# Expert rows asked for five tiles ahead, two rows to a piece, constants in two loads, first expert loads in attention's last batch

## The chip, the cores and the metric

The kernel runs on one core of one Trainium2 chip. The metric is the device time of one execution in microseconds (us). TensorE multiplies matrices, VectorE, ScalarE and GpSimd (POOL) do the elementwise work, SyncE (SP) issues nearly all DMA transfers from one queue in program order, and GpSimd issues the indirect ones, which scatter rows to computed places.

## The reference

The input x is 16 batches of 512 tokens of 128 numbers. Its layer norm feeds a linear attention and a mixture of experts, and all three are added. What matters of it:

```
xn  = layernorm(x)
q,k = lrpe(silu(xn@Wq)), lrpe(silu(xn@Wk)); v = xn@Wv        # 16 heads of 8
att = ((q k^T) * tril) v @ Wo * sigmoid(xn@G1@G2); att = layernorm(att)*gamma + beta
topw, sel = top_k(xn@Wg, 3); topw = softmax(topw)            # 12 experts
ffn = sum over the 3 of topw * (gelu(xn@Wup[e] + bup[e]) @ Wdown[e] + bdown[e])
out = x + att + ffn
```

## The kernel before, in words

There are three stages and a tail.

**Stage A** normalises the 16 batches, transposes them, computes the router's logits and picks three experts for each token. VectorE runs group(i), which takes the statistics of batch i, aggregates those of batch i-1 and hands the variance of batch i-2 to GpSimd (L906, L907), which raises it to the power -1/2 (L462). Between the groups VectorE computes the rotary angles step by step (angles(i), L947); ahead of the first step it waits for all constants and theta (L1108, L1109) and casts two of the constants (L1111). TensorE's first matmul multiplies the two factors of the gate (L570), and ScalarE copies it (L762).

**Attention** goes chunk by chunk, four chunks of 128 tokens a batch. v of a chunk is stored to memory (keep_v, L326) and read back in four transfers as a block-diagonal mask copy (load_vmask, L332), which the chunk's output matmuls (L673, L678) wait for. ScalarE's copy_vg (L810, L811) makes v. In SyncE's queue the last batch runs load_vmask of chunk c+1, then keep_v of chunk c+2. Meanwhile GpSimd scatters a copy of each token's row, with its weight and result address, to its place in the list sorted by expert (rows_sorted, 130 numbers = 520 bytes a row).

**The expert stage** runs over tiles of the sorted rows: 90 tiles of two blocks of 128 rows, and 23 tiles of one block. A ring of RING = 6 slots holds rows (ring_x), results (ring_y) and one expert's weights (ring_w, 578 KB). A round n is six tiles (n, j); j = 0 to 4 have two blocks, j = 5 has one, and a last round has five tiles of one block. TensorE's iteration j of stage_c (L745) transposes the rows of the tile two ahead (rows_T, L709), runs the up matmuls of the tile one ahead (L720), and the down matmuls of its own (L731). VectorE copies the transposed rows, adds the bias (add_bias, L1206) and multiplies by the weight (L1211). GpSimd scatters the result rows, one indirect DMA a block (L544). SyncE asks for the next rows of a slot (load_rows, L402 or L404) once the scatters of that slot's previous tile have landed (y_stored), and for the slot's next weights (load_expert, L385) once the previous tile has been biased. In its queue, iteration j of round n issues the rows of the tile ROWS_AHEAD = 4 ahead and then the weights of tile (n+1, j). At the start of most rounds it also loads a batch of x again (load_res, L409), 256 KB, for finishing the attention output in VectorE's spare time. Ahead of the stage, after attention's last transfer, SyncE loads the weights of tiles 0 and 1, the rows of tiles 0 to 3, and the weights of tiles 2 to 5 (L392 to L414). The last chunk's output projection (L738) comes after the transposes of the first two tiles; from it follow the last attention statistics on VectorE, and one power operation of GpSimd over all of them (L535, its instruction at L462), ahead of GpSimd's first scatter of results.

**The tail** reads the three result rows of each token back and adds them to x and the attention output.

## Time and profile before

| | |
|---|---|
| median of the runs (3) | 838.13 us (837.52 to 845.26) |
| the profiled execution, its own time | 839.01 us |
| its span, first to last instruction | 837.2 us |
| granted TensorE clock, mean | 0.944 |
| busy: TensorE matmul, VectorE, ScalarE, GpSimd | 732.7, 467.1, 369.5, 480.3 us |
| DMA moved | 151.39 MB, mean 181 GB/s |

Times in the views count from the span's start. A line such as L709 is a line of the kernel; PE is TensorE, DVE VectorE, ACT ScalarE, POOL GpSimd, SPq the queue of SyncE. "e_banks<-cst,route_buf" says what an instruction writes and reads; x4 says that four alike are merged. In square brackets stands how long the engine was idle before, and what ended that. Matmul ends are modelled, starts are measured.

### The profile page before, as it was taken

Reading aid. Unit: us, or ns where it says so; the run is one execution under the profiler, and the core shown is the slowest. Engines: PE = TensorE matmul, PEld = TensorE weight load, DVE = VectorE, ACT = ScalarE, POOL = GpSimd, SP = SyncE. Lnnn points to the kernel's source line nnn. Section 1 sums busy time; section 2 is a strip of 40 time slices with the busy share of each in tenths; the row PEclk is TensorE's granted clock in tenths of the full one; section 3 lists DMA queues with packets and bytes.
Section 4 is the critical chain, followed back from the end, with each engine's and each line's share of the span. In section 5 each row is a group of like instructions: output and inputs, shape, how many; then the busy total and the mean of one; then the engine's idle time right before and its main releaser. Section 6 shows DMA issues by size and latency. Waiting matters only on the chain.

```text
span 837.2 us, 30407 instructions
## 1 busy us (share of the span) xinstructions
PE 732.7 (88%) x10905; PEld 672.2 (80%) x10905; DVE 467.1 (56%) x1385; ACT 369.5 (44%) x991; POOL 480.3 (57%) x586
## 2 busy tenths in 40 slices
PE   4994999999999999979899999999999999999400
PEld 3883888988899888868898998998889989989400
DVE  6968566666676666753344444444344444443286
ACT  4773454554455445533344444443444444444200
POOL 5423777787768777507565555555555555555400
PEclk9966899999999999988999999999999999999855
DMA  7531333333333333335777777877777878777499
GB/s 219 176 104 35 101 90 91 99 84 91 95 89 76 97 93 98 85 104 211 244 244 233 242 241 235 241 241 233 233 247 229 265 224 256 244 243 232 136 378 355
DMA packets 149859, 151.39 MB, mean 181 GB/s; under 512 B 50560, under 2 KB 126608, under 8 KB 149824
## 3 DMA queue, kind: packets, MB, share of 16 engines
q1 hardware_dynamic: 136896, 123.78, 49.8%
q0 software_dynamic: 12928, 27.17, 9.1%
q8 instruction: 18, 0.29, 0.2%
q14 instruction: 17, 0.14, 0.1%
HBM read 111.15 MB, written 39.73 MB: 180 GB/s over the span
## 4 chain that ended last, share of the span: by engine, by line
PE 43%; DMA 28%; SPq 9%; issue 7%; DVE 6%; POOL 4%; ACT 1%; POOLq 0%; DVEq 0%; ACTq 0%
PE bank L731 9%; DMA y_rows<-route_buf 9%; DMA route_buf<-rows_sorted 8%; DMA kept_v<-v_sb 6%; SPq L332 5%; PE bank L720 5%; PE e_banks L607 5%; PE e_banks L720 5%; PE bank L592 4%; DMA big<-y_rows 4%; PE bank L678 3%; PE bank L597 2%; PE bank L685 2%; PE bank L673 2%; PE e_banks L709 2%
## 5 line engine op out<-in xcount | busy, mean ns | idle before, releaser
L544 POOL DMA_INDIRECT y_rows<-route_buf x203 | 198.4, 978 | 59.1 <-issue 59.0
L531 POOL DMA_INDIRECT rows_sorted<-big,pos_slot x192 | 188.9, 984 | 61.3 <-issue 60.5
L731 PEld LDWEIGHTS bank<-ring_w_all,energy_sb 128*128 128x128 f32 x1624 | 197.2, 192 | 4.7
L731 PE MATMUL bank<-ring_w_all,energy_sb 128*128 128x128 f32 x1624 | 199.6, 275 | 0.0
L1206 DVE TENSOR_TENSOR route_buf<-bank,ring_w_all 128x256 f32<-128x256 f32 (+1 forms) x113 | 44.9, 398 | 213.8 <-PE bank L731 213.8
L879 ACT ACTIVATE energy_sb<-e_banks,ring_w_all 128x256 f32<-128x256 f32 (+1 forms) x228 | 93.8, 465 | 131.4 <-PE e_banks L720 130.2
L1074 DVE TENSOR_TENSOR energy_sb<-e_banks,cst 128x640 f32<-128x640 f32 x128 | 99.6, 820 | 55.5 <-PE e_banks L607 54.3
L879 ACT ACTIVATE energy_sb<-bank,ring_w_all 128x256 f32<-128x256 f32 (+1 forms) x224 | 83.0, 433 | 101.6 <-PE bank L720 100.8
L720 PE MATMUL e_banks<-silu,ring_w_all 128*128 128x256 f32 (+1 forms) x456 | 107.4, 379 | 0.0
L542 POOL TENSOR_TENSOR turn<-cst 128x1 f32 (+1 forms) x113 | 35.0, 310 | 103.9 <-DVE route_buf L1211 103.4
L720 PE MATMUL bank<-silu,ring_w_all 128*128 128x256 f32 (+1 forms) x448 | 89.9, 344 | 0.0
L720 PEld LDWEIGHTS e_banks<-silu,ring_w_all 128*128 128x128 f32 x456 | 81.8, 193 | 8.9
L607 PE MATMUL e_banks<-roped,km 32*64 32x32 f32 (+3 forms) x4096 | 72.2, 252 | 10.9 <-DVE energy_sb L1074 9.4
L607 PEld LDWEIGHTS e_banks<-roped,km 32*64 32x64 f32 x4096 | 63.5, 133 | 20.5 <-DVE energy_sb L1074 9.6
L720 PEld LDWEIGHTS bank<-silu,ring_w_all 128*128 128x128 f32 x448 | 71.3, 191 | 5.9
L592 PE MATMUL bank<-xt,wqk 128*128 128x128 f32 x512 | 72.5, 287 | 0.6 <-ACT silu L794 0.5
L592 PEld LDWEIGHTS bank<-xt,wqk 128*128 128x128 f32 x512 | 65.0, 199 | 1.3 <-ACT silu L794 0.6
L709 PE MATMUL e_banks<-cst,route_buf 128*128 128x128 f32 x203 | 43.0, 286 | 21.6 <-DMA route_buf<-rows_sorted 21.1
L801 ACT ACTIVATE km<-roped,cst 128x256 f32<-128x256 f32 x128 | 58.2, 506 | 0.0
L1211 DVE TENSOR_SCALAR route_buf<-route_buf 128x128 f32<-128x128 f32 x203 | 53.8, 303 | 4.0
L1068 DVE COPY silu<-e_banks 128x256 f32<-128x256 f32 (+1 forms) x113 | 44.3, 392 | 18.6 <-PE e_banks L709 16.7
L678 PE MATMUL bank<-energy_sb,vmask 128*32 128x128 f32 (+3 forms) x2048 | 51.9, 243 | 0.7 <-DMA vmask<-kept_v 0.7
(130 smaller groups left out, 891.6 us busy)
## 6 DMA issues: line engine op xcount, KB each, us to landing
ring_w_all<-experts SPq DMA_DIRECT2D x113, 578.0 KB, 4.1
big<-y_rows SPq DMA_DIRECT2D x16, 768.0 KB, 8.2
route_buf<-rows_sorted SPq DMA_DIRECT2D x90, 130.0 KB, 3.6
ring_w_all<-x SPq DMA_DIRECT2D x16, 256.0 KB, 3.0
kept_T<-ring_w_all SPq DMA_DIRECT2D x16, 256.0 KB, 2.1
xt<-kept_T SPq DMA_DIRECT2D x64, 64.0 KB
kept_v<-v_sb SPq DMA_DIRECT2D x64, 64.0 KB
vmask<-kept_v SPq DMA_DIRECT2D x256, 16.0 KB
```

The lines of the kernel that those rows point to most:

```text
L531: pool.indirect_dma_start(rows_sorted, bass.IndirectOffsetOnAxis(pos_slot[:, k, t:t + 1], 0), big_rows[:, t, :], None).then_inc(scattered, 16)
L544: pool.indirect_dma_start(y_rows, bass.IndirectOffsetOnAxis(ring_x[j][:, c, D:D + 1].bitcast(U32), 0), ring_y[j][:, c, :], None).then_inc( ...
L592: mm = pe.matmul(QK_BANK[:, i * P:(i + 1) * P], wqk[:, i, :], xt[c][:], start=True, stop=True)
L607: mm = pe.matmul(bank[g][64 * a:64 * a + 64, span(j)], km[c % 2][rows, a, j, :, :].rearrange("p x m -> p (x m)"), roped[c][rows, 2 * a, KW ...
L678: mm = pe.matmul(O_BANK[32 * g:32 * g + 32, KW * j:P], vmask[c][:, j, g:D:G], energy_of(c % 2)[:, g, span(j)], start=(c == 0 and j == 0), ...
L709: mm = pe.transpose(bank[j % 2][:, c * P:(c + 1) * P], ring_x[j][:, c, 0:D], const("ident"))
L720: mm = pe.matmul(bank[2 + 2 * (j % 2) + f // 2][:, (f % 2) * MT:(f % 2) * MT + width], ring_w[j][:, f * P:(f + 1) * P], xT[j % 2][:, 0:wid ...
L731: mm = pe.matmul(bank[6 + j % 2][:, c * D:(c + 1) * D], hid[j % 2][:, f, c * P:(c + 1) * P], ring_w[j][:, W_DOWN + f * D:W_DOWN + (f + 1) ...
L801: op = act.activation(km[c % 2][:, :, :, x, :], roped[c][:, 1:4:2, :].rearrange("p a (j m) -> p a j m", m=KW), ACT.Copy, scale=const("pair ...
L879: op = act.activation(hid[j % 2][:, f, 0:width], bank[2 + 2 * (j % 2) + f // 2][:, (f % 2) * MT:(f % 2) * MT + width], ACT.Gelu, bias=ring ...
L1074: dve.tensor_tensor(energy_of(c)[:, g:g + 2, :], e_banks[:, g:g + 2, 0:BLOCKS], const("causal").unsqueeze(1).broadcast_to([P, 2, BLOCKS]), ...
L1211: op = dve.tensor_scalar(ring_y[j][:, c, :], ring_y[j][:, c, :], ring_x[j][:, c, D + 1:ROW], None, ALU.mult)
```

## The change

Five edits. (1) ROWS_AHEAD is 5, so that a tile's rows stand one tile earlier in SyncE's queue, ahead of the weights of the slot after. (2) Row 2p and row 2p+1 of a two-block tile go to partition p, so that each partition reads 1,040 contiguous bytes in place of two pieces of 520; which token lies in which place of the tile changes, and the result address travels with the row. (3) The table of constants is loaded in two parts: the identity and the exponent first, the rest behind three batches of x; the router's weights move up; VectorE waits for the rest of the constants after group(1), and its angle steps run one group later. (4) The gate's matmul and copy move into batches 4 and 5 of stage A. (5) In attention's last batch keep_v comes ahead of load_vmask, and the first two weight loads and the first two row loads are issued between them; behind the batch, weights and rows of tiles 2 to 4 alternate.

```diff
-ROWS_AHEAD = 4
+ROWS_AHEAD = 5
...
-for _name, _width in (("ident", P), ("causal", BLOCKS), ...
+for _name, _width in (("ident", P), ("minus_half", 1), ("causal", BLOCKS), ...
+FIRST_CONSTS = CONSTS["minus_half"][1]
...
-    pairs_t = rows_sorted[0:PAIR_ROWS, :].rearrange("(s c p) d -> s p c d", c=MT // P, p=P)
+    pairs_t = rows_sorted[0:PAIR_ROWS, :].rearrange("(s p c) d -> s p c d", c=MT // P, p=P)
...
             load_x(0)
-            sp.dma_start(cst[:], consts).then_inc(consts_loaded, 16)
+            sp.dma_start(cst[:, 0:FIRST_CONSTS], consts[:, 0:FIRST_CONSTS]).then_inc(first_consts_loaded, 16)
+            load_x(1)
+            sp.dma_start(wcat[:, 2 * D:CAT], wv_router[:, D:D + E]).then_inc(router_loaded, 16)
+            load_x(2)
             sp.dma_start(theta_sb[:], theta2).then_inc(theta_loaded, 16)
-            for b in range(1, 3):
+            sp.dma_start(cst[:, FIRST_CONSTS:], consts[:, FIRST_CONSTS:]).then_inc(consts_loaded, 16)
+            for b in range(3, X_RING):
                 load_x(b)
             sp.dma_start(g1t_sb[:], g1t).then_inc(gates_loaded, 16)
             sp.dma_start(g2_sb[:], g2).then_inc(gates_loaded, 16)
-            sp.dma_start(wcat[:, 2 * D:CAT], wv_router[:, D:D + E]).then_inc(router_loaded, 16)
-            for b in range(3, X_RING):
-                load_x(b)
...
             def stage_b(b):
                 last = known(b, B - 1)
                 for c in range(CH):
+                    if last and c < 2:
+                        keep_v(b, c + 2)
                     if not (last and c == CH - 1):
                         load_vmask(b + (c + 1) // CH, (c + 1) % CH)
...
-                    if not (last and c >= 2):
+                    if not last:
                         keep_v(b + (c + 2) // CH, (c + 2) % CH)
+                    if last:
+                        first_loads(c)
...
+            def first_loads(c):
+                if c == 0:
+                    sp.wait_ge(tiles_ready, 1)
+                    load_expert(0, 0)
+                if c == 1:
+                    sp.wait_ge(scattered, 16 * (PT + K * NT))
+                    load_rows(0, 0)
+                    load_rows(0, 1)
+                if c == 2:
+                    load_expert(0, 1)
...
-            sp.wait_ge(tiles_ready, 1)
-            for j in range(2):
-                load_expert(0, j)
-            sp.wait_ge(scattered, 16 * (PT + K * NT))
...
-            for j in range(ROWS_AHEAD):
-                load_rows(0, j)
             for j in range(2, RING):
                 load_expert(0, j)
+                if j < ROWS_AHEAD:
+                    load_rows(0, j)
...
         def _(pool):
-            pool.wait_ge(consts_loaded, 16)
+            pool.wait_ge(first_consts_loaded, 16)
...
         def _(pe):
-            pe.wait_ge(consts_loaded, 16)
-            pe.wait_ge(gates_loaded, 32)
-            pe.matmul(bank[6][:, 0:D], g1t_sb[:], g2_sb[:], start=True, stop=True).then_inc(gate_w_done, 1)
+            pe.wait_ge(first_consts_loaded, 16)
...
                 router(b)
+                if b == 4:
+                    pe.wait_ge(gates_loaded, 32)
+                    pe.matmul(bank[6][:, 0:D], g1t_sb[:], g2_sb[:], start=True, stop=True).then_inc(gate_w_done, 1)
...
-            act.wait_ge(gate_w_done, 1)
-            act.copy(wcat[:, D:2 * D], bank[6][:, 0:D]).then_inc(gate_w_ready, 1)
...
                 copy_logits(b)
+                if b == 5:
+                    act.wait_ge(gate_w_done, 1)
+                    act.copy(wcat[:, D:2 * D], bank[6][:, 0:D]).then_inc(gate_w_ready, 1)
...
                 group(i)
-                if i == 0:
+                if i == 1:
                     dve.wait_ge(consts_loaded, 16)
                     dve.wait_ge(theta_loaded, 16)
...
-                if i < 11:
-                    angles(i)
+                if 1 <= i < 12:
+                    angles(i - 1)
```

## Rows read from the trace of the kernel before

**Rows 1.** Waits of all engines, whole span: engine line waited for, total us, times, longest
```profile
PE e_banks L709 <- DMA route_buf<-rows_sorted: 21.1, 26, 3.7
```

**Rows 2.** Busy time by stretch: stretch, us, engines' busy us (count), PEclk, DMA share, GB/s
```profile
1.70:5.40 3.70, 0.00 (x0) 0.00 (x0) 0.87 (x4) 0.29 (x1) 0.00 (x0) 1.00 0.91 309
...
417.30:766.90 349.60, 336.73 (x2355) 313.99 (x2354) 157.61 (x475) 152.22 (x384) 203.88 (x273) 1.00 0.77 240
```

**Rows 3.** Timeline, TensorE, expert stage, L709: start us, us, operation, [idle <-releaser]
```profile
417.29 0.27 PE L709 MATMUL e_banks<-cst,route_buf 128*128 128x128 f32 x1
...
651.40 0.38 PE L709 MATMUL e_banks<-cst,route_buf 128*128 128x128 f32 x2
...
658.86 0.27 PE L709 MATMUL e_banks<-cst,route_buf 128*128 128x128 f32 x1
662.48 0.38 PE L709 MATMUL e_banks<-cst,route_buf 128*128 128x128 f32 x2
...
668.22 0.38 PE L709 MATMUL e_banks<-cst,route_buf 128*128 128x128 f32 x2
...
766.86 0.27 PE L709 MATMUL e_banks<-cst,route_buf 128*128 128x128 f32 x1
```

**Rows 4.** Timeline, all engines, one round of the expert stage; L404 loads rows
```profile
518.60 0.44 PE L709 MATMUL e_banks<-cst,route_buf 128*128 128x128 f32 x2
...
530.71 0.42 DVE L1206 TENSOR_TENSOR route_buf<-bank,ring_w_all 128x256 f32<-128x256 f32 x1 [2.13 <-PE bank L731]
...
533.77 0.96 POOL L544 DMA_INDIRECT y_rows<-route_buf  x1 [0.32 <-issue]
...
538.40 0.38 SPq L404 DMA_DIRECT2D route_buf<-rows_sorted  x1
539.63 0.33 SPq L385 DMA_DIRECT2D ring_w_all<-experts  x1
...
540.72 0.39 SPq L409 DMA_DIRECT2D fin<-x  x1
540.72 0.44 PE L709 MATMUL e_banks<-cst,route_buf 128*128 128x128 f32 x2 [0.58 <-DMA route_buf<-rows_sorted]
...
541.39 0.38 SPq L404 DMA_DIRECT2D route_buf<-rows_sorted  x1
...
545.05 0.44 PE L709 MATMUL e_banks<-cst,route_buf 128*128 128x128 f32 x2 [0.37 <-DMA route_buf<-rows_sorted]
```

**Rows 5.** DMA issues, whole span: out<-in, queue, count, KB each, median us to landing
```profile
ring_w_all<-experts SPq DMA_DIRECT2D x113, 578.0 KB, 4.1
...
route_buf<-rows_sorted SPq DMA_DIRECT2D x23, 65.0 KB, 1.7
```

**Rows 6.** Line L544 (scatters), 404 to 790, its last line
```profile
DMA to landing us min/median/max: 2.3/2.7/5.5
```

**Rows 7.** Timeline, all engines, end of attention and start of the expert stage
```profile
362.42 0.28 ACT L811 ACTIVATE gate_all<-bank 128x128 f32<-128x128 f32 x1
...
364.21 1.08 SPq L326 DMA_DIRECT2D kept_v<-v_sb  x1
...
366.68 1.74 SPq L332 DMA_DIRECT2D vmask<-kept_v  x4
...
371.21 1.04 PE L673 MATMUL bank<-roped,state_sb 128*32 128x128 f32 x16 [1.95 <-DMA vmask<-kept_v]
...
377.04 1.15 PE L709 MATMUL e_banks<-cst,route_buf 128*128 128x128 f32 x4 [3.73 <-DMA route_buf<-rows_sorted]
...
381.25 10.56 POOL L462 TENSOR_TENSOR out_rstd<-out_rstd,cst 128x64 f32<-128x64 f32 x1 [30.57 <-DVE out_rstd L1180]
```

**Rows 8.** Timeline, VectorE, the first microseconds
```profile
6.18 0.59 DVE L1111 CAST count_w<-cst 128x128 bf16<-128x128 f32 x2 [1.79 <-DMA theta_sb<-theta]
6.70 0.47 DVE L951 TENSOR_SCALAR rot<-cst,theta_sb 128x512 f32<-128x512 f32 x1
...
8.52 0.16 DVE L906 TENSOR_SCALAR shift<-mv 128x4 f32<-128x4 f32 x1
```

## What the change is predicted to do

> **What bounds the kernel now.** I read the waits first. TensorE waits 26 times, 21.1 us in all, for rows of the sorted tokens to land in front of the transposes at L709 [rows 1]. So the expert stage is where a row load can be worth time. The busy time by stretch says how much: from 417.30 to 766.90 TensorE works 336.73 of 349.60 us, its granted clock is 1.00 throughout, and the DMA engines are 0.77 busy [rows 2]. It is a TensorE stage with holes; since the ends of matmuls are modelled in that view, I size the holes by starts.
>
> The timeline of L709 sizes the holes. A round is five tiles of two blocks and one of one block (printed x1). The transposes of that one stand at 417.29 and, sixteen rounds on, at 766.86 [rows 3], so a round takes 349.57 / 16 = 21.85 us. An unhindered round can be put together in the same view: 651.40 to 658.86 is two intervals of 3.73; 658.86 to 662.48 is 3.62; 662.48 to 668.22 is 5.74 for two; and one more interval with nothing but pair work is again 3.73. Sum 3 x 3.73 + 3.62 + 5.74 = 20.55 us. The holes are 1.30 us a round, 20.8 us in sixteen rounds. That is the most this stage can give.
>
> Why there are holes is seen along one lap of ring slot 3 [rows 4]. The tile's rows are transposed at 518.60, its last matmul is behind it at 530.71 (three intervals later, when the bias starts), its second scatter is issued at 533.77, SyncE may load new rows into the slot at 538.40 when that scatter has landed, and TensorE has them at 540.72. Without holes the first piece is 3.73 + 3.73 + 3.62 = 11.08. The others are 3.06, 4.63 and 2.32. Sum 21.09 against a round of 20.55: the ring of six is 0.54 us too short a lap. In slot 4 SyncE's own order adds to it: the rows asked for at 541.39 stood behind an expert load (539.63) and the load of x (540.72), and arrived only at 545.05, 3.66 us after the issue [rows 4]. So a lap is too long by a landing and a queue, and not by an engine's work.
>
> **The change part by part.** *Five tiles ahead.* The slot is still freed by the same scatter, so a load that waited for the scatter gains nothing. What changes is its place in SyncE's queue: one expert load earlier and, at the round's end, ahead of the load of x. For slot 4 the load can start 1.23 us (538.40 to 539.63) and one issue of some 0.5 us after 538.40, at about 540.1 in place of 541.39, and the 256 KB of x are not ahead of it. With a landing of 2.3 to 2.8 it is there at 542.4 to 542.9, ahead of 540.72 + 3.73 = 544.45: that hole goes. What is queued behind the waiting row load now is the expert load of the next slot: its issue moves from the bias of one tile to the landing of the tile before. In the shown round slot 4's weights would be asked for right behind slot 3's rows, where 539.63 stands now. They land in 4.1 [rows 5], at 543.7, and are used first by the up matmuls a tile behind the transposes of slot 4, after 544.45 + 3.73 = 548.2. I cost this at nothing; what hides it is those 4.5 us, and weights later than that would stall TensorE directly.
>
> *Two rows side by side.* A load of 130 KB becomes 128 pieces of 1,040 bytes in place of 256 of 520. No row shows such a piece. The bounds are 2.32 (the undisturbed lap above, nothing gained) and 1.7 (the load of one block, 128 pieces of half the size [rows 5]). I take 1.95, being the same number of pieces as the 1.7 with more bytes: 0.37 a lap. The pieces are taken from 520 bytes up. The Trainium skill (DMA: Bandwidth & Descriptors, "Why small descriptors are slow") speaks against this: joining consecutive descriptors is worth it only at 256 bytes or less. By that rule the landing stays at 2.32 and the time is that of the first rival below.
>
> Together: slot 3's lap becomes 11.08 + 3.06 + 4.63 + 1.95 = 20.72, 0.17 over the round. The scatter's landing varies between 2.3 and 5.5 [rows 6], so I leave 0.3 us of holes a round. Gain 1.00 x 16 = **16 us**; bounds 0.4 x 16 = 6.4 (slot 3's 0.54 stays and the landings' jitter adds as much again) and 20.8.
>
> *First experts' loads in attention's last batch.* TensorE now starts the last chunk at 371.21 after waiting 1.95 for the mask copies of v, and then waits 3.73 more until the first rows are there at 377.04 [rows 7]. The new order stores v of chunk 3 before the masks of chunk 2: when ScalarE is done with it (362.42 + 0.28) in place of 364.21, about 1.5 us sooner. Its landing took 2.47 (364.21 to 366.68); with 578 KB of weights ahead of it, it may take up to 4.1. Then SyncE issues the masks of chunk 2 (1.74) and two row loads (about 1.0), so the last masks are asked for between 366.0 and 366.9, against 366.68. TensorE began 4.53 after that issue; its earlier work lasted until 371.21 - 1.95 = 369.26. So the last chunk starts at 370.5 to 371.4, taken 370.7, gain 0.5. After its 2.1 us (371.21 to 373.3) the rows are there, asked for some 5 us before, and the wait of 3.73 is gone. That is 4.2 us at the transposes, and the same at the output projection of the last chunk right behind them. On that depends GpSimd's power operation at 381.25, 10.56 us long, which holds all scatters back [rows 7]; it moves with it, so the ring's first laps move too. The two stalls of the first laps may close or widen by some 2 us, as scatters and loads meet anew; I count 1.8 for the faster landings there: **6 us**, bounds 3 and 8. Should the masks land late, the cover of the row loads is gone and 0.5 is lost, not gained.
>
> *Constants in two loads.* VectorE now takes up the constants at 6.18 and hands on the first variance at 8.52 [rows 8]. Of x, three batches of 256 KB come ahead of the larger part now, in place of one. That stretch moved 309 GB/s [rows 2], so 512 KB more make them 1.7 us later: the casts start at 7.9 in place of 6.18. Between the casts' start and the variance there remain the casts and one angle step, (6.70 - 6.18) + 0.47 = 1.0, in place of 2.34, for the second batch's statistics now come ahead of the wait and the second angle step behind the variance [rows 8]. So the first variance is there at 8.9 in place of 8.52. I take **0.3 us lost**, bounds 0.5 gained and 0.9 lost. The gate's matmul and copy (under 1 us, moved to batches 4 and 5) hide behind VectorE, which paces that stage; without that cover they cost what they take.
>
> *The tail.* The five single tiles wait on the same laps; 0.5 us gained, bounds 0 and 1.5. The collecting of results behind them is untouched.
>
> Sum against the profiled execution's own 839.0 (span 837.2 and 1.8 around it): 839.0 - 16 - 6 - 0.5 + 0.3 = 816.8. That execution lies 0.9 above the median of 838.13, so I say **816**.
>
> **Rivals.** *The pieces don't matter.* The landing stays 2.32, a lap stays 0.54 over, with the same 0.13 of jitter 0.67 of holes: gain 0.63 x 16 = 10, time 822. For it: the DMA engines move the same bytes. Against it: half as many pieces of 520 bytes land 0.6 sooner. The Trainium skill's page on DMA, named above, would have it this way.
>
> *The weights get in the way of the masks.* The first 578 KB stand ahead of the store of v, TensorE starts its last chunk up to 2 us later than now, and the power operation starts with it: of 6 us about 1 is left. Time 821, with the first rival 827. For it: an expert load lands in 4.1, the store in 2.47.
>
> *The other side: each row load lands behind an expert load.* An expert load now goes out 1.23 after each row load, so each scatter and each row load may meet one. The row load after other loads took 3.66 [rows 4]. A lap is then 11.08 + 3.06 + 4.63 + 3.66 = 22.43, 1.88 over: 0.58 more than now, 16 x 0.58 = 9 lost, 6 gained elsewhere, 841. With the longest scatter landing, 5.5, it is 2.75 over: 16 x 1.45 = 23 lost, 855. It decides from 1.30 + 6.2 / 16 = 1.69 over, that is from 22.24 - 14.14 = 8.1 us for the two landings together, which are now 4.63 + 2.32 = 6.95. Against it: the tiles are 3.7 apart, so the expert load has a start of some 2.3 on the next row load.
>
> **How the numbers follow.** Forecast 0.60 (its own range 809 to 821), pieces don't matter 0.20, masks late 0.10, the other side 0.06, half of it within 1%, something else that leaves all as it is 0.04. A measurement here tells about 1% (8.4 us) from no change. Faster: 0.60 + 0.20 + 0.10 = 0.90. Within 1%: 0.03 + 0.04 = 0.07. Slower: 0.03. The range takes all bounds together: low 839.0 - 20.8 - 8 - 1.5 - 0.5 = 808, less 0.9 for the median, 807; high 839.0 - 6.4 - 3 + 0.9 = 830.5, 830 by the median. It leaves out about 1 in 10.
>
> **What would show it.** Right: L709's wait for rows falls from 21.1 to under 7 us, rounds of 20.6 to 21.0, row loads that land in about 2, TensorE's first transposes at about 373 and the power operation at about 377, the first variance between 8.0 and 9.4. Wrong: rounds that stay above 21.5 with TensorE waiting for rows (the lap is set by scatters that meet expert loads), a wait of the up matmuls for weights, or a last chunk that starts after 371.2.

## The result, and the profile after

The kernel after takes 834.16 us (median) where the kernel before, beside it, takes 840.89: a ratio of 0.9933, 95% interval 0.9909 to 0.9957. Predicted were 816 us and a range of 807 to 830. It is faster by 0.7%, less than a third of what was forecast; an outcome within 1% had been given a chance of 0.07. The profiled execution took 833.69 us, its span is 831.9.

The lost part is found by laying five places of the two timelines side by side. First the lines of before that did not stand ahead (ScalarE's last copy of v; TensorE's last transposes; the DMA issues of two-block row loads, with the median time to landing last):

```profile
362.26 0.27 ACT L810 COPY v_sb<-bank 128x128 f32<-128x128 f32 x1 [0.77 <-PE bank L597]
...
781.01 0.27 PE L709 MATMUL e_banks<-cst,route_buf 128*128 128x128 f32 x1
...
route_buf<-rows_sorted SPq DMA_DIRECT2D x90, 130.0 KB, 3.6
```

The one-block transposes of [rows 3] mark the counted rounds: at 417.29 the first, at 766.86 the last. The same places after, where L724 is the line of the transposes: ScalarE's copy, the one-block transposes sixteen rounds apart that answer to [rows 3], and the last transposes.

```profile
364.97 0.27 ACT L822 COPY v_sb<-bank 128x128 f32<-128x128 f32 x1 [0.77 <-PE bank L609]
...
416.31 0.27 PE L724 MATMUL e_banks<-cst,route_buf 128*128 128x128 f32 x1
...
759.84 0.27 PE L724 MATMUL e_banks<-cst,route_buf 128*128 128x128 f32 x1
...
775.66 0.33 PE L724 MATMUL e_banks<-cst,route_buf 128*128 128x128 f32 x1 [0.82 <-DMA route_buf<-rows_sorted]
```

| stretch, us | before | after | change | predicted |
|---|---|---|---|---|
| start to ScalarE's last copy of v | 362.26 | 364.97 | +2.7 | +0.3 |
| from there to the first counted transposes | 55.03 | 51.34 | -3.7 | -6 |
| sixteen rounds | 349.57 | 343.53 | -6.0 | -16 |
| from the last counted to the very last transposes | 14.15 | 15.82 | +1.7 | -0.5 |
| from there to the end of the span | 56.17 | 56.19 | 0 | 0 |

The sum is -5.3, as the spans have it. Each term came out worse, and the rounds alone lack 10 us. The first row is no measure of the change: in a second execution of the kernel after (e10, below) the same copy of v stands at 370.51, 5.5 us later than here. TensorE's waits and the stretch of the sixteen rounds, in the views of [rows 1] and [rows 2]:

```profile
PE e_banks L724 <- DMA route_buf<-rows_sorted: 16.3, 23, 1.6
...
416.32:759.85 343.53, 334.12 (x2355) 313.57 (x2354) 157.79 (x475) 152.34 (x384) 203.97 (x273) 1.00 0.76 244
```

TensorE still waits 16.3 us for rows, where under 7 was the sign of a right forecast, and a round takes 343.53 / 16 = 21.47 us, just under the 21.5 that was named as a sign of a wrong one. This execution was a lucky one: its round is the shortest of all traces here with this ring, and in e10 it is 21.65. The DMA issues, and the landing of the scatters (the last line answers to [rows 6]):

```profile
ring_w_all<-experts SPq DMA_DIRECT2D x113, 578.0 KB, 4.0
...
route_buf<-rows_sorted SPq DMA_DIRECT2D x90, 130.0 KB, 2.5
...
DMA to landing us min/median/max: 2.3/3.8/4.9
```

These medians can't be set beside those of before (3.6 above, 2.7 in [rows 6]). The view takes them only from transfers whose landing it can tie to their issue: of the scatters these are slot 5's before (18 of some 200) and slot 4's after (37), of the two-block row loads slot 4's before and those of slots 0, 3 and 4 after. The next table takes all six slots from the same traces: the mean, over rounds 3 to 16, from the issue of a tile's last scatter, or of its row load, to its landing. Below stand TensorE's waits for rows by slot, summed over the full rounds behind the first.

| us | slot 0 | 1 | 2 | 3 | 4 | 5 | all |
|---|---|---|---|---|---|---|---|
| scatter to landing, before | 4.17 | 3.03 | 2.84 | 4.15 | 2.82 | 3.23 | 3.37 |
| scatter to landing, after | 4.29 | 2.68 | 4.27 | 2.70 | 3.86 | 4.53 | 3.72 |
| row load to landing, before | 2.71 | 3.23 | 3.06 | 2.48 | 3.60 | 4.45 | 3.26 |
| row load to landing, after | 2.25 | 3.31 | 2.33 | 3.38 | 2.58 | 3.67 | 2.92 |
| waits for rows, before | 1.3 | 2.7 | 4.6 | 3.8 | 3.2 | 0 | 15.6 |
| waits for rows, after | 1.6 | 1.8 | 8.6 | 0.5 | 0 | 0 | 12.5 |

Over all slots row loads land 0.34 us sooner and scatters 0.35 us later. What one landing gained, the other lost. Other scatters are the slow ones now. Before, an expert load was issued within 0.8 us of 21 of these 84 scatters, after, of 43; those land in 4.6 and 4.5 us on average, the rest in 3.0 and 2.9. In slot 3 such meetings fell from 11 of 14 to 2, in slot 2 they rose from none to 11. The timeline of one lap of slot 2, all engines, the lines that matter (L559 scatters, L394 loads weights, L402 rows):

```profile
526.74 0.96 POOL L559 DMA_INDIRECT y_rows<-route_buf  x1 [0.30 <-issue]
526.86 0.33 SPq L394 DMA_DIRECT2D ring_w_all<-experts  x1
...
531.92 0.33 SPq L402 DMA_DIRECT2D route_buf<-rows_sorted  x1
533.16 0.33 SPq L394 DMA_DIRECT2D ring_w_all<-experts  x1
533.67 0.33 SPq L402 DMA_DIRECT2D route_buf<-rows_sorted  x1
...
534.09 0.43 PE L724 MATMUL e_banks<-cst,route_buf 128*128 128x128 f32 x2 [1.08 <-DMA route_buf<-rows_sorted]
```

An expert load is now issued 0.12 us behind the tile's second scatter. That scatter frees the slot only at 531.92, 5.2 us after its issue; the rows then land in about 2, too late by 1.08. In the kernel before, the waits lay ahead of slots 2, 3 and 4; now slot 2 has most of them, in 15 of 17 rounds, and slot 4 has none.

The end of attention, answering to [rows 7] (L330 stores v, L336 loads masks):

```profile
365.43 0.37 SPq L394 DMA_DIRECT2D ring_w_all<-experts  x1
365.84 0.43 SPq L330 DMA_DIRECT2D kept_v<-v_sb  x1
366.31 3.64 SPq L336 DMA_DIRECT2D vmask<-kept_v  x4
...
371.13 1.75 SPq L336 DMA_DIRECT2D vmask<-kept_v  x4
...
375.65 0.67 PE L688 MATMUL bank<-roped,state_sb 128*32 128x128 f32 x16 [1.31 <-DMA vmask<-kept_v]
...
376.85 0.66 PE L724 MATMUL e_banks<-cst,route_buf 128*128 128x128 f32 x4
...
380.58 10.56 POOL L477 TENSOR_TENSOR out_rstd<-out_rstd,cst 128x64 f32<-128x64 f32 x1 [28.19 <-DVE out_rstd L1195]
```

The wait of 3.73 for the first rows is gone, as said. But the store of v lies behind 578 KB of weights and takes 5.3 us (365.84 to 371.13) in place of 2.47. The last chunk starts 10.7 us behind ScalarE's copy in place of 8.95. From that copy the transposes are 2.9 us sooner (11.9 for 14.8). That the last chunk starts at 375.65, after the 371.2 named as a sign of a wrong forecast, is in part the later copy (2.7 us).

The start, VectorE, answering to [rows 8], and the first stretch of [rows 2]:

```profile
9.68 0.36 DVE L1126 CAST count_w<-cst 128x128 bf16<-128x128 f32 x2 [4.02 <-DMA cst<-consts]
...
10.36 0.16 DVE L921 TENSOR_SCALAR shift<-mv 128x4 f32<-128x4 f32 x1
...
1.70:5.40 3.70, 0.00 (x0) 0.00 (x0) 1.86 (x12) 0.29 (x1) 0.85 (x2) 1.00 0.85 234
```

The constants are there at 9.68, not 7.9, and the first variance at 10.36, 1.8 us later than before.

### The profile page after: what moved, and what is told of

It reads as the page before. It is cut to its first block, busy times and chain, and to the rows that moved or that the text cites. A ratio compares the mean times of both kernels' runs of the same rounds, so it can differ in the third digit from the quotient of the medians.

```text
span 831.9 us, 30394 instructions
## 1 busy us (share of the span) xinstructions
PE 731.1 (88%) x10905; PEld 672.7 (81%) x10905; DVE 467.4 (56%) x1385; ACT 369.9 (44%) x991; POOL 479.1 (58%) x586
## 4 chain that ended last, share of the span: by engine, by line
PE 54%; DMA 23%; DVE 7%; issue 6%; SPq 6%; POOL 4%; ACT 1%; POOLq 0%; DVEq 0%; ACTq 0%
PE bank L746 12%; DMA y_rows<-route_buf 9%; PE bank L735 7%; PE bank L604 6%; PE e_banks L619 5%; DMA route_buf<-rows_sorted 5%; PE e_banks L735 5%; DMA big<-y_rows 4%; PE bank L693 3%; DMA kept_v<-v_sb 3%; SPq L336 3%; PE bank L609 3%; PE bank L688 3%; PE bank L700 3%; PE e_banks L724 2%
## 5 line engine op out<-in xcount | busy, mean ns | idle before, releaser
L559 POOL DMA_INDIRECT y_rows<-route_buf x203 | 198.8, 979 | 59.1 <-issue 56.9
L735 PE MATMUL e_banks<-silu,ring_w_all 128*128 128x256 f32 (+1 forms) x456 | 105.7, 375 | 0.1
L619 PE MATMUL e_banks<-roped,km 32*64 32x64 f32 (+3 forms) x4096 | 73.0, 253 | 9.6 <-DVE energy_sb L1089 6.8
L724 PE MATMUL e_banks<-cst,route_buf 128*128 128x128 f32 x203 | 42.0, 280 | 16.4 <-DMA route_buf<-rows_sorted 16.3
```

The source lines that it names most:

```text
L559: pool.indirect_dma_start(y_rows, bass.IndirectOffsetOnAxis(ring_x[j][:, c, D:D + 1].bitcast(U32), 0), ring_y[j][:, c, :], None).then_inc( ...
L619: mm = pe.matmul(bank[g][64 * a:64 * a + 64, span(j)], km[c % 2][rows, a, j, :, :].rearrange("p x m -> p (x m)"), roped[c][rows, 2 * a, KW ...
L724: mm = pe.transpose(bank[j % 2][:, c * P:(c + 1) * P], ring_x[j][:, c, 0:D], const("ident"))
L735: mm = pe.matmul(bank[2 + 2 * (j % 2) + f // 2][:, (f % 2) * MT:(f % 2) * MT + width], ring_w[j][:, f * P:(f + 1) * P], xT[j % 2][:, 0:wid ...
```

## The experiments

The theory after the result: expert loads lengthen the landings of scatters and row loads, whichever they meet, and a row load that stands behind a scatter's landing pays for both. The rivals: the scatters' landings are long of themselves; it is the size of the pieces; or the DMA engines are simply full.

**The two edits of the ring, one at a time.**

```diff
 e1: -pairs_t = ... "(s p c) d -> s p c d"   +pairs_t = ... "(s c p) d -> s p c d"
 e2: -ROWS_AHEAD = 5                         +ROWS_AHEAD = 4
```

> The kernel after, with one edit undone: a two-block tile's rows are laid out as in the kernel before, two pieces of 520 bytes a partition. Theory one (the pieces buy nothing, for a row load is as quick in both kernels where nothing else is under way, about 2.0 us; what it waits for are other transfers): the time stays within 1.5 us of the kernel after, 833 to 836, rounds of 21.4 to 21.6 us, although the DMA packets go back from 138,500 to about 150,000. Rival, the prediction's term (a landing shorter by 0.37 us a lap, 16 laps): about 6 us slower than the kernel after, near 840, rounds near 21.85.

> The kernel after with ROWS_AHEAD = 4: the rows of a tile stand one place later in SyncE's queue again, behind an expert load and behind the load of x; all else as after. Theory one (the six us that the rounds gained come from this place in the queue): rounds back at 21.8 to 21.9 us, time 839 to 841, TensorE's wait for rows back above 20 us in all, and the scatters of slots 0 and 2 land in 3 us again. Rival (the rounds gained from the single piece a partition): rounds stay near 21.5, time near 834.

> The kernel after, unchanged, on the same chip as the three runs beside it, as their measure. If the round of 21.47 us is the kernel's and not that execution's: 21.4 to 21.6 again, the tail at 15.5 to 16.5 us, the first variance between 10 and 11 us. If the traces vary more than the edits: rounds outside 21.3 to 21.7.

Transposes sixteen rounds apart in e1, e2 and the kernel after once more (e10), one pair each:

```profile
415.46 0.27 PE L724 MATMUL e_banks<-cst,route_buf 128*128 128x128 f32 x1
762.07 0.27 PE L724 MATMUL e_banks<-cst,route_buf 128*128 128x128 f32 x1
```

```profile
418.74 0.27 PE L724 MATMUL e_banks<-cst,route_buf 128*128 128x128 f32 x1
766.50 0.27 PE L724 MATMUL e_banks<-cst,route_buf 128*128 128x128 f32 x1
```

```profile
422.25 0.27 PE L724 MATMUL e_banks<-cst,route_buf 128*128 128x128 f32 x1
768.69 0.27 PE L724 MATMUL e_banks<-cst,route_buf 128*128 128x128 f32 x1
```

Rounds of 21.66, 21.74 and 21.65 us. The kernel after alone differs by 0.18 a round from one execution to another, and e3 and e7 below, whose ring is the same, have 21.58 and 21.72. So neither edit's share of the time can be told from one trace; together, against the one trace of the kernel before, they are worth 0.1 to 0.4 of the 1.30 us of holes. What can be told is which edit moved the landings. With four ahead again (e2) the scatters of slot 2 land in 2.73 us and those of slot 3 in 4.12, an expert load is issued within 0.8 us of 24 of the 84, and TensorE's waits are back ahead of slots 3 and 4 (5.0 and 4.5 us, 2.3 ahead of slot 2). With the pieces undone (e1) slots 2 and 3 stay at 3.91 and 3.01, and slot 2 keeps 8.1 us of waits. So the order did it, not the pieces. The times say little: 0.9964 (0.9932 to 0.9996) for e1, 0.9953 (0.9922 to 0.9984) for e2, 0.9918 (0.9884 to 0.9952) for the kernel after on another chip. One thing is clear in e2: from the last counted to the very last transposes it takes 14.36 us (766.50 to 780.86), as before, while the kernel after takes 15.82 and 15.78. Five ahead lost 1.5 us there (15.82 - 14.36).

**Expert loads an eighth as large.**

```diff
-sp.dma_start(ring_w[j], at(experts, e))
+sp.dma_start(ring_w[j][:, 0:WROW // 8], at(experts, e)[:, 0:WROW // 8])
```

The first load of each slot stays whole.

> The kernel after, but from round 1 on an expert load fetches only the first eighth of an expert's columns (72 KB in place of 578); the rest of a slot's weights stay those of its first tile, so the results of later tiles are those of wrong experts. TensorE, VectorE, ScalarE and GpSimd do the same work. Theory one (scatters and row loads land late because they share the DMA engines with an expert load issued at the same moment): nearly all scatters land in 2.3 to 2.9 us, row loads in about 2.0, the holes go, and a round takes 20.5 to 20.7 us in place of 21.47. Rival (the lap is set by GpSimd's issue, VectorE's bias and the landings of scatters as they are without other traffic): rounds of 21.2 to 21.5, scatters still of up to 5 us.

```profile
419.33 0.27 PE L726 MATMUL e_banks<-cst,route_buf 128*128 128x128 f32 x1
...
748.20 0.27 PE L726 MATMUL e_banks<-cst,route_buf 128*128 128x128 f32 x1
...
route_buf<-rows_sorted SPq DMA_DIRECT2D x90, 130.0 KB, 2.1
ring_w_all<-experts SPq DMA_DIRECT2D x107, 72.0 KB, 2.0
```

328.87 / 16 = 20.55 us a round, the figure that the prediction put together for an unhindered round. Its one time is 820.55 us. With the same scatters, the same order and the same GpSimd, the holes are gone. In rounds 3 to 16 the mean landing of a slot's last scatter lies between 2.3 and 2.7 us in all slots; in the kernel after it lies between 2.7 and 4.5. So it is the expert loads that lengthen the landings, and GpSimd is not the bound.

**Four smaller loads; x in quarters.**

```diff
 e6: +for a in range(0, WROW, WROW // 4):
 e6: +    sp.dma_start(ring_w[j][:, a:a + WROW // 4], at(experts, e)[:, a:a + WROW // 4])
 e8: +load_res(n - 1, res_c, [2 + j])
 e8: +load_res(n, res_c, [j - 4])
```

In e8 the two lines stand behind the expert loads of j = 0, 1 and j = 4, 5.

> The kernel after, with each expert load issued as four loads of a quarter of the columns (128 pieces of 1,156 bytes each in place of 128 of 4,624); same bytes. Theory one (a scatter's short pieces queue behind the long pieces of an expert load in the DMA engines, one after each): scatters that meet weights land sooner, the mean landing of slots 0 and 2 falls from 4.2 to about 3.2 us, rounds of 20.8 to 21.2, time 4 to 10 us shorter. Rival (what counts is the bytes that are under way, not their pieces): landings as in the kernel after, rounds of 21.4 to 21.6, time unchanged. Rival two (four issues of about 0.4 us a tile delay SyncE): row loads go out up to 1.2 us later, rounds of 21.8 or more.

> The kernel after, with the 256 KB of x that are read again in each round issued as four loads of 64 KB, one behind each expert load of slots 4, 5, 0 and 1, in place of one load ahead of slot 5's rows; same bytes. Theory one (each transfer of another kind takes DMA time from the lap that it meets, and one lap a round meets all of x: that is the hole that now stands once a round, ahead of slot 2): the hole shrinks, rounds of 20.8 to 21.2 us in place of 21.47, time 4 to 9 us shorter. Rival (the expert loads alone fill the laps, and x is one byte in six): rounds of 21.35 to 21.55, time unchanged within 2 us.

In e6 the landings became even: slot by slot the mean of scatters is 3.2 to 3.7 us (2.7 to 4.5 after) and of row loads in slots 0 to 4 it is 3.0 to 3.1 (2.2 to 3.4 after). Their sum hardly fell (6.45 us over all slots, 6.64 after), and the rounds are 21.60 us (ratio 0.9964, 0.9928 to 1.0000). Smaller pieces share the delay out differently; they take little of it away. In e8 the rounds are 21.76 us, the waits ahead of slot 2 are 7.6, and the ratio is 0.9929 (0.9898 to 0.9959): the load of x is not the cause of the hole. In the time the rivals came in, in both runs; theory one held only in that e6's slowest scatters land sooner (slot 2: 4.27 to 3.33).

**Rows no longer behind the landing.** If the landing of the scatter is what the row load pays for, it should not wait for it. What keeps the slot is only that the scatter reads its addresses, and the multiplication its weights, from the rows:

```diff
 load_rows:  -wait(sp, y_stored[j], stored(n, j))
             +wait(sp, xTs_ready, RING * (n - 1) + j + 1)
 copy_xT:    +wait(dve, y_stored[j], stored(n, j))
             +dve.tensor_copy(row_at[:, kept], ring_x[j][:, 0:blocks(n, j), D].bitcast(I32))
             +dve.tensor_copy(row_weight[:, kept], ring_x[j][:, 0:blocks(n, j), D + 1])
 scatter:    -ring_x[j][:, c, D:D + 1]         +row_at[:, 2 * j + c:2 * j + c + 1]
 add_bias:   -ring_x[j][:, c, D + 1:ROW]       +row_weight[:, 2 * j + c:2 * j + c + 1]
```

> The kernel after, but a tile's result addresses and weights are copied by VectorE into buffers of their own (two copies of two columns a tile, ahead of the copy of the transposed rows), and the scatter and the multiplication read those. So a slot takes new rows as soon as its transposed rows are copied, some 14 us before its scatters have landed; the scatters still hold back the reuse of the result buffer and of the copies. Bytes, weights and scatters stay as they are. Theory one (the holes are there because a row load stands behind the landing of a scatter, which the expert loads make long; TensorE itself is not slowed by the traffic): row loads are asked for some 11 us ahead of use, TensorE's waits for rows fall from about 16 us to under 3, rounds of 20.5 to 20.8 us, time 10 to 17 us shorter than the kernel after, 0.975 to 0.982 of the kernel before, although scatters still land in 2.3 to 5.5 us. Rival (the DMA engines' bytes are the bound, whatever the order): some other wait takes the place, up matmuls for weights or the result buffers, and rounds stay at 21.3 or more.

Transposes sixteen rounds apart, TensorE's waits, the stretch, the row loads and the landing of the scatters:

```profile
416.20 0.27 PE L726 MATMUL e_banks<-cst,route_buf 128*128 128x128 f32 x1
...
745.07 0.27 PE L726 MATMUL e_banks<-cst,route_buf 128*128 128x128 f32 x1
```

```profile
PE e_banks L726 <- DMA route_buf<-rows_sorted: 0.7, 1, 0.7
...
416.21:745.08 328.87, 328.87 (x2355) 312.37 (x2354) 171.23 (x667) 152.22 (x384) 204.29 (x273) 1.00 0.82 255
...
route_buf<-rows_sorted SPq DMA_DIRECT2D x90, 130.0 KB, 3.7
...
DMA to landing us min/median/max: 2.2/3.1/4.3
```

815.64 us, 0.9634 of the kernel before (0.9588 to 0.9680). A round is 20.55 us again, with the full expert loads. Row loads land in 3.85 us over all slots, slower than in either kernel (3.26 and 2.92), and in the counted rounds nobody waits for them; TensorE is busy 328.87 of 328.87 us. The DMA engines are busier (0.82) than in the kernel after (0.76), so they were not full. From the last counted to the very last transposes it takes 12.10 us. This kernel beats both, and by more than the 10 to 17 us expected: against e10 the sixteen rounds give 17.6 us, the stretch from the last copy of v to them 3.7, and the last tiles 3.7.

**The start.** e3 undoes it in the kernel after, e12 in e11; e7 puts the constants behind five batches of x and the casts behind group 4.

```diff
 e3, e12: -sp.dma_start(cst[:, 0:FIRST_CONSTS], consts[:, 0:FIRST_CONSTS])
          +sp.dma_start(cst[:], consts)
          ...
          -if 1 <= i < 12: angles(i - 1)   +if i < 11: angles(i)
 e7:      -for b in range(3, X_RING):      +for b in range(5, X_RING):
          -if i == 1:                      +if i == 4:
          ...
```

> The kernel after with the start-up of the kernel before: all constants in one load ahead of the x batches 1 and 2, the router's weights behind the gate's, the casts after the first group, the angle steps one group earlier, the gate's matmul and copy first. Theory one (the start-up of the kernel after costs what its first variance is late, and nothing behind takes it back): first variance at 8.5 in place of 10.36, the scatter of the pad rows 2.1 us sooner, ScalarE's copy of the v of chunk 2 of the last batch near 358 in place of 360.7, and the time 2 to 2.7 us shorter than after, 831 to 832. Rival, the prediction's term: 0.3 us. Rival two (slack ahead of attention or at its end swallows it): no difference, 834.

> The kernel after, with theta and the second part of the constants loaded behind five batches of x in place of three, and VectorE taking them up after group 4 in place of group 1, with two angle steps a group from there. In the kernel after VectorE stands still for 4.02 us ahead of the casts, with the statistics of two batches already in hand. Theory one (that wait, and not the work, made the start of the kernel after late): the first variance at 5.7 to 6.5 us in place of 10.36, no wait of VectorE above 1 us in front of the casts, the stage's last choices 2 to 4 us sooner, time 1.5 to 4 us shorter than the kernel after on the same chip. Rival (VectorE's total work paces stage A, and the angle steps now stand in the way later): the first variance sooner, the end of the stage where it was, no difference in time.

> The same, with the start-up of the kernel before (all constants in one load, gate first). Theory one (the start of the kernel after is late by the 2 us that its first variance is late, and the stage's end with it): the last variance of stage A at 51 to 52 us in place of 53 to 56, and the time 1 to 4 us shorter than the run beside it; it is then the fastest of all these kernels, 0.972 to 0.980 of the kernel before. Rival (attention's own variation or its end swallows it): the same time as the run beside it, within 1 us.

In e3 the first variance is at 8.75 and the last of the stage at 51.4, as before, against 10.36 and 53.4 after. The time, 0.9915 (0.9881 to 0.9950), can't be told from the kernel after. In e7 VectorE waits only 0.73 us ahead of the casts and the first variance is at 6.32, but the last one at 52.9, and the ratio is 0.9939 (0.9910 to 0.9968). So an early first variance does not by itself bring the end of the stage forward. That VectorE's work paces the stage isn't shown: from 12 to 53 us it is busy 35.40 of 41.00 us in e7, and TensorE 34.96. In e12 the first variance is at 8.87 and the last at 53.9, where e11 has it; 814.84 against 815.64 us. So the loss at the start shows at its place, about 2 us, though not each time: e14 below, which starts like the kernel before, has its first variance at 10.79. That the loss reaches the end isn't shown, for attention itself varies more: ScalarE's last copy of v lies anywhere between 361 and 372 us in these traces.

**The last batch.** e4 moves the first expert load behind the last masks; e9 moves also the third row load ahead of them, and in the last full round puts weights ahead of rows; e13 undoes the whole edit in e11.

```diff
 e4, e9: -if c == 0: load_expert(0, 0)   +if c == 2: load_expert(0, 0)
 e9:     +if c == 1: load_rows(0, 2)
         ...
         +if last and j < LAST: load_expert(n + 1, j)   (ahead of the rows)
 e13:    -if last: first_loads(c)
         -if last and c < 2: keep_v(b, c + 2)
         ...
```

> The kernel after, with the first expert load moved behind the last masks of v (beside the second one); the first two row loads stay ahead. Theory one (the 578 KB hold back the store of chunk 3's v, which took 5.3 us in place of 2.5, and the masks behind it): the store lands in 2.5 us, the masks of chunk 3 are asked for near 369, TensorE's last chunk starts near 373.5 in place of 375.65, and the power operation and all behind it come 2 us sooner: 832. Rival (what holds the last chunk is the chain of VectorE and TensorE, late by 2.7 us from the start-up): last chunk at 375 or later, time 834. Rival two (the weights are then what the first up matmul waits for): up matmuls at or after 378, time 834.

> The kernel after with two edits in SyncE's order. First, in attention's last batch three row loads stand ahead of the last masks and both expert loads behind them, and each later row load one place sooner. Second, in the last full round each expert load goes out ahead of the row load of its iteration. Theory one (weights in front of the store of v cost the last chunk about 1.4 us, which the kernel with only the weights moved lost again at the third tile's rows; and in the last tiles the weights, held back by landings, run beside the rows): last chunk within 9.6 us of ScalarE's copy of its v in place of 10.7, no wait of the third tile's transposes, 14.2 to 14.8 us from the last single tile of the rounds to the last transposes in place of 15.8; time 2 to 4 us shorter than the kernel after. Rival (both stretches are given back by the ring, whose laps set the end): no difference.

> The kernel whose slots take new rows early (e11), with the edit of attention's last batch undone: masks ahead of the store of v, both first expert loads and all first row loads behind the batch, as in the kernel before. In that kernel the ring has no holes, so what an edit ahead of it is worth stays visible at the end. Theory one (the edit is worth what the traces of before and after show at this place: the first transposes 11.9 us behind ScalarE's last copy of v in place of 14.8, the power operation 15.6 in place of 19.0): 2.5 to 3.5 us slower than e11, 818 to 819 where e11 has 815.6. Rival (the first scatters wait for GpSimd's power operation and the last statistics, and the ring takes a late start back): within 1 us of e11.

e4 and e9 are inconclusive: 0.9936 (0.9898 to 0.9974) and 0.9924 (0.9892 to 0.9956). In e4 the third tile's rows came 2.31 us late, but so they do by anything from 0.2 to 2.1 us in kernels that don't have this edit (e3, e7). In e9 the store of v lands in 1.6 us, and still the last masks are asked for 5.1 us after it (367.15 to 372.20) in place of 5.3: the masks of chunk 2 and three row loads stand between them in SyncE's queue. So the last chunk starts 10.3 us behind ScalarE's copy in place of 10.7. From the last counted to the very last transposes it takes 14.18 us in e9 (765.30 to 779.48) in place of 15.82: the weights of the last tiles, issued ahead, don't run beside their rows any more. Neither is large enough for the time to show it. e13 shows more in its trace. Its lines, then those of e11 (last copy of v, first transposes):

```profile
361.08 0.27 ACT L813 COPY v_sb<-bank 128x128 f32<-128x128 f32 x1 [0.77 <-PE bank L600]
...
376.98 1.11 PE L715 MATMUL e_banks<-cst,route_buf 128*128 128x128 f32 x4 [5.72 <-DMA route_buf<-rows_sorted]
...
413.69 0.27 PE L715 MATMUL e_banks<-cst,route_buf 128*128 128x128 f32 x1
```

```profile
368.17 0.27 ACT L824 COPY v_sb<-bank 128x128 f32<-128x128 f32 x1 [0.77 <-PE bank L611]
...
380.55 0.66 PE L726 MATMUL e_banks<-cst,route_buf 128*128 128x128 f32 x4
```

From the copy of v to the first transposes 15.9 us undone, 12.4 with the edit; to the first counted transposes 52.6 and 48.0. Against e11 the edit is worth 3.5 us at the transposes and 1.1 behind them. Against e16 below, the kernel of e11 on e13's own chip (13.3 and 48.8 us), it is 2.6 and 1.3.

**All edits undone, and the pieces, where the ring has no holes.** e14 is the kernel before with the early copies, e15 is e11 with pieces of 520 bytes, e16 is e11 again; e13 to e16 ran on one chip.

> The kernel before, with none of the change's edits, but with the early copies of e11: a slot takes new rows as soon as its transposed rows are copied. Theory one (of the change only the edit of the last batch is worth something once the rows don't wait; the order and the pieces worked on those waits alone, and the start is a loss of up to 2 us): rounds of 20.55 us, 1 to 4 us slower than e11, 816.5 to 819.5. Rival (order and pieces are worth something of their own): rounds above 20.7 and 5 us or more slower.

> The kernel e11 with two pieces of 520 bytes a partition in a two-block tile's row load in place of one of 1,040. Theory one (a row load's landing is no longer on the path): the same time as e11 within 0.5 us, rounds of 20.55, row loads that land some 0.2 us later. Rival (more pieces lengthen the expert loads and scatters beside them so far that something waits): rounds of 20.7 or more, 2 us slower.

> e11 unchanged, as the measure of the three beside it on the same chip: 815 to 818 us, rounds of 20.55.

Medians: e13 814.23, e14 817.74, e15 812.45, e16 811.32 us; the ratios to the kernel before are 0.9684, 0.9705, 0.9661 and 0.9627, each uncertain by some 0.006. Rounds are 20.55 us in all but e14 (20.57), whose rows, asked for four ahead, still came 1.43 us late once among the last tiles. So without the holes the whole change is worth about 6 us, a figure hardly larger than its uncertainty. The traces put 4 to 5 of it on the last batch and 1.8 on the last tiles (13.87 us from the last counted to the very last transposes in e14, 12.10 in the others); the pieces can't be told from nothing.

## Why the prediction was wrong, step by step

- **What bounds the kernel: right.** The expert stage is TensorE with holes of 1.30 us a round, and an unhindered round takes 20.55: e5 and e11 show that figure to the hundredth. All 20.8 us were there to be had.
- **"So I leave 0.3 us of holes a round": this step failed.** 0.92 were left (21.47 less 20.55; 1.10 in e10). The lap of slot 3, with its scatter's landing of 4.63 kept as it was, stood for all six slots, and only the queue and the row landing were shortened. For slots 3 and 4 that went as forecast: their waits fell from 3.8 and 3.2 us to 0.5 and 0 (2.4 and 0 in e10). But the new order issues an expert load within 0.8 us of twice as many scatters (43 of 84, 21 before), and the long landing moved on: slot 3's went from 4.15 to 2.70, slot 2's from 2.84 to 4.27, and slot 2's waits from 4.6 to 8.6 (7.3 in e10). "I cost this at nothing" was asked only of the weights themselves, and for them it was right: no up matmul waited. What it did to the scatters beside them was left out of the sum.
- **The other side, in part right.** Its mechanism, landings behind expert loads, is what happened, but to one of the two landings of a lap, not to both: 3.72 and 2.92 us over all slots, 6.64 together as before (3.37 and 3.26), far from the 8.1 from which it would have decided. It had 0.06.
- **Two rows side by side: mis-sized.** 0.37 us a lap was predicted; e1 and e15 show no gain that can be measured. The 1.7 that the estimate leaned on is the landing of one load, in the last round, the only one-block load whose landing the view knows; those of slot 5 took 4.45 on average. The quickest row load into slots 0 to 4 took 2.04 us in the kernel before and 2.01 after. So the first rival was right on this step, and so was the rule of the Trainium skill that it leaned on (DMA: Bandwidth & Descriptors, "Why small descriptors are slow"): 520 bytes is past the size where joining pays, and some 11,500 packets fewer (e16 against e15) bought nothing that can be measured.
- **The last batch: right in kind, too large.** Predicted 4.2 at the transposes and 1.8 behind; e13 shows 3.5 and 1.1 against e11, 2.6 and 1.3 against e16, the kernel after itself 2.9 and 0.8. The masks-behind-weights rival came in at its place (the store took 5.3 us, the last chunk is 1.7 later), but not by the weights alone: the masks of chunk 2, put at 1.74 us of SyncE's queue, took 3.64, and with the weights out of the way the last masks came hardly sooner (e9). The rows, which were there in time, hid most of it.
- **The constants: mis-sized.** 512 KB at 309 GB/s were to cost 1.7 us; the casts came 3.5 us later. That rate was not held with three loads of x ahead: the same first stretch, 1.70 to 5.40, moved 234 GB/s after, and the second part, issued at 3.80, took 5.9 us. What was said to follow the casts held (0.68 us to the variance, 1.0 predicted).
- **The tail: wrong in sign.** Five ahead puts the last weights behind landings, beside the rows of the single tiles; three of the five waited, and 1.5 us were lost; with four ahead (e2) or with those weights issued first (e9) they come back.

## What to carry to other kernels

A lap through a ring is a sum of landings, and a landing is not a constant: before an order is changed, ask of each transfer, in every slot and not only in the one that waits now, what will be issued beside it, and size the landing with that neighbour, not from the row as it stands. A median of landings says little until it is known which transfers it counts. When a load waits for a landing only because a few columns are still needed, copy those columns and free the slot earlier; two small copies a tile on an engine with time to spare took away what none of the reorderings tried here could. And where stalls differ from one execution to the next, an edit's price is easier to read in the trace of a kernel from which the stalls are gone.

## What the runs showed of the hardware

- Small transfers of different size landed in nearly the same time: 72 KB of weights in 2.0 us and 130 KB of rows beside them in 2.1 (medians, e5), 64 KB of scattered rows in 2.2 at the quickest. The Trainium skill (DMA: Bandwidth & Descriptors, "Anatomy of one DMA") puts the fixed cost of a DMA that GpSimd issues at some 2 us, most of it the wait until the last write is confirmed. The size agrees with the 2.2 of the scatters, which GpSimd issues; what that time is spent on, no run here shows.
- An indirect scatter of 64 KB took 2.2 us at the quickest and up to 5.5 ([rows 6]); in the kernel after it took 4.5 on average with an expert load issued within 0.8 us of it, and 2.9 without. Loads cut in four evened this out and hardly shortened the sum (e6).
- GpSimd spends 0.98 us on most of its indirect DMAs, and the second of a tile is issued mostly 1.29 us behind the first, in every kernel here.
- The time of attention was not steady: with the same code, ScalarE's last copy of v stood at 364.97 and 370.51 us in two executions of the kernel after.
